# Turning the attention output with DMA transposes instead of on TensorE, with the gate product and the second normalisation moved within the step

**Profiler page.** How to read it: one execution, slowest core, us unless ns; L and a number is a source line. 1 busy time by engine, 2 the same in 40 slices (tenths; PEclk the granted TensorE clock), 3 DMA queues, 4 the chain that set the end, 5 groups by cost and what they waited for, 6 DMA issues and landing times.

```text
span 2930.0 us, 73209 instructions
## 1 busy us (share of the span) xinstructions
PE 2809.9 (96%) x26626; PEld 2144.8 (73%) x26626; DVE 2071.8 (71%) x5461; ACT 1709.2 (58%) x4291; POOL 1799.9 (61%) x2188
## 2 busy tenths in 40 slices
PE   6999999999999999669999999999999999999998
PEld 5888888888888888546776767677676776767676
DVE  5888888888888888646657566665756666575664
ACT  5888888888888888524444444444444444444443
POOL 3666666666666666545655556565555656555564
PEclk9999999999999999889999999999999999999999
DMA  2443333333333333265666667686665666656562
GB/s 72 113 117 91 91 90 87 89 89 91 89 90 91 91 88 88 71 127 111 123 128 115 118 118 120 122 122 128 110 124 114 121 126 118 123 117 124 111 122 32
DMA packets 506300, 308.80 MB, mean 105 GB/s; under 512 B 354508, under 2 KB 454580, under 8 KB 505908
## 3 DMA queue, kind: packets, MB, share of 16 engines
q1 hardware_dynamic: 436820, 221.48, 32.3%
q0 software_dynamic: 69120, 82.62, 19.8%
HBM read 164.67 MB, written 76.02 MB: 82 GB/s over the span
## 4 chain that ended last, share of the span: by engine, by line
PE 53%; DVE 2%; issue 1%; ACT 1%; DMA 1%; POOL 1%; SPq 0%; ACTq 0%; POOLq 0%; DVEq 0%
PE ps_s L735 9%; PE ps_s L737 8%; PE ps_s L736 8%; PE ps_t L737 6%; PE ps_t L735 6%; PE ps_t L736 6%; PE ps_v L737 3%; PE ps_v L735 3%; PE ps_v L736 3%; ACT sb_g L684 1%; PE ps_c L737 1%; PE ps_c L736 1%; PE ps_c L735 1%; DVE sb_h_lo L1233 1%; DVE sb_z L1253 0%
## 5 line engine op out<-in xcount | busy, mean ns | idle before, releaser
L684 ACT ACTIVATE sb_g<-ps_s,sb_b1e 128x512 f32<-128x512 f32 (+1 forms) x768 | 458.7, 602 | 411.5 <-PE ps_s L737 331.7
L583 ACT ACTIVATE sb_xg<-ps_s,sb_mn 128x77 f32<-128x77 f32 x2048 | 469.3, 341 | 161.1 <-DVE sb_mn L1020 158.9
L735 PE MATMUL ps_s<-sb_xT,sb_w_hi 128*128 128x512 f16 (+1 forms) x1536 | 520.7, 339 | 42.0 <-DMA sb_xT<-sb_xg 25.1
L546 POOL DMA_INDIRECT sb_xg<-token_rows,sb_gidx x320 | 363.6, 1136 | 299.5 <-DVE sb_gidx L1214 211.7
L536 POOL DMA_INDIRECT out_x<-sb_y,sb_toki x320 | 507.4, 1585 | 63.4 <-issue 63.4
L736 PE MATMUL ps_s<-sb_xT,sb_w_hi 128*128 128x512 f16 (+1 forms) x1536 | 518.4, 338 | 0.0
L737 PE MATMUL ps_s<-sb_xT,sb_w_lo 128*128 128x512 f16 (+1 forms) x1536 | 518.4, 337 | 0.0
L1233 DVE TENSOR_TENSOR sb_h_lo<-sb_g,sb_h_hi 128x512 f16<-128x512 f32 (+1 forms) x768 | 460.9, 600 | 26.3
L694 ACT ACTIVATE sb_y<-sb_z,sb_eww 128x256 f32<-128x256 f32 x320 | 162.6, 508 | 536.9 <-DVE sb_z L1253 534.2
L460 POOL TENSOR_TENSOR sb_xg<-sb_xg,sb_gp 128x616 f32<-128x616 f32 x256 | 355.3, 1388 | 158.0 <-ACT sb_xg L583 153.3
L735 PE MATMUL ps_t<-sb_w_hi,sb_h_hi 128*128 128x256 f16 x1536 | 418.7, 273 | 0.0
(11 more groups left out here) (174 smaller groups left out, 6709.2 us busy)
## 6 DMA issues: line engine op xcount, KB each, us to landing
sb_w1st<-in_w SPq DMA_DIRECT2D x32, 1024.0 KB, 5.2
sb_w2st<-in_w SPq DMA_DIRECT2D x32, 1024.0 KB, 5.8
sb_xin<-in_x SPq DMA_DIRECT2D x64, 256.0 KB
sb_res<-in_x SPq DMA_DIRECT2D x64, 256.0 KB, 3.2
out_x<-sb_x SPq DMA_DIRECT2D x64, 256.0 KB, 3.2
token_rows<-sb_rows SPq DMA_DIRECT2D x64, 256.0 KB, 2.7
sb_kblk<-sb_kc SPq DMA_DIRECT2D x512, 9.6 KB, 1.9
sb_xg<-token_rows,sb_gidx POOLq DMA_INDIRECT x320, 4.3
```

Source lines behind the costliest of these rows:

```text
L546: pool.indirect_dma_start(xg[:, j, :], None, token_rows, bass.IndirectOffsetOnAxis(gidx[:, par, j:j + 1], 0)).then_inc(gathered[j], 16)
L583: ins = act.activation(ex[:, j % 2, SK * h:SK * h + SK], ps_s[:, h // HB, SK * (h % HB):SK * (h % HB) + SK], ACT.Exp, bias=mn[:, j % 2, h: ...
L684: act.activation(g32[:, f % 2, 0:n], up_bank(f)[:, 0:n], ACT.Gelu, bias=b1e[:, par, f:f + 1], scale=1.0 / WS).then_inc(gelu_done, 1)
L735: pe.matmul(o, a_hi, b_hi, start=first, stop=False)
```

**Starting point.**

| what | value |
|---|---|
| time, median of 3 runs | 2931.94 us (2928.29 to 2937.58) |
| the profiled execution: its time, its span | 2931.82 us, 2930.0 us |
| PE busy, whole span | 2809.9 us (96%) |
| 600 to 900 us (first stage): PE, DVE, ACT, POOL busy | 293.66, 253.38, 244.75, 207.54 us |
| probabilities-times-v matmuls in that stretch (40 a step) | 650 |
| 1200 to 1300 us (end of the first stage, start of the second): PE busy | 51.12 us |
| 1300 to 2000 us (second stage): PE busy | 694.62 us |
| PE waits from 1200 us on: for xT's DMA, for GELU | 25.1 us (once), 14.2 us (33 times) |

**Reference program.**

```python
# x: (64, 256, 256), ctx: (64, 77, 256)
attn = softmax(q @ k.T / sqrt(dh) + neg) * group_prob
out  = (attn @ v).transpose(0, 2, 1, 3).reshape(B, S, 256)
x    = x + out @ wo_k + wo_b
xt   = layernorm(x)
probs = softmax(xt @ gate_w + gate_b)          # top 2 of 32
he   = gelu(xe @ w1[e] + b1[e]); ye = he @ w2[e] + b2[e]
x    = x + weighted sum of ye over the two experts of a row
```

**Patch.** The four TensorE transposes of `att` go away. ScalarE writes its high half and VectorE its low half straight from SBUF into `att16`, and two transposing DMAs from SyncE turn both halves into `aT`. The gate product moves from before to behind the scores of unit 1; the second normalisation moves forward on VectorE, GpSimd and ScalarE; the exponential of the two top logits moves to the next step; GpSimd's scatters are spread. In the second stage the words of the slots are loaded two experts ahead, and their arithmetic comes first in an expert on VectorE.

```diff
 # SyncE
+                c = s.back(2)
+                if c.exists():
+                    sp.wait_ge(att_lo_done, c.n + 1)
+                    if after(c.n):
+                        sp.wait_ge(proj_done, c.n)
+                    for t in range(TT):
+                        sp.dma_start_transpose(out=aT[:, t, :, :], in_=att16[:, t, :]).then_inc(aT_turned, 16)
...
 # GpSimd: the chain ve2, nm2, rs2, nb2 comes ahead of group_probs(b, 1)
...
+                group_probs(b, 1)
+                if e.exists():
+                    scatter(e, K + 1, 1)
...
 # ScalarE, start of the step
-                    act.activation(aT_hi[:, :, :, :].rearrange("p t c q -> p (t c q)"), ps_b[:, :], ACT.Copy).then_inc(aT_hi_done, 1)
...
 # ScalarE, between probs_copy(b, 0) and exp_unit(b, 2); it was behind probs_copy(b, 1)
+                if c.exists():
+                    act.wait_ge(nb2_done, c.n + 1)
...
+                    for t in range(TT):
+                        ins = act.activation(xn2[:, t, :], x1[:, c.par, t, :], ACT.Identity, bias=nb2[:, t:t + 1], scale=rs2[:, t:t + 1])
...
 # ScalarE, behind q_hi
+                if o.exists():
+                    act.wait_ge(norm_done, UNITS * (o.n + 1))
+                    if after(o.n):
+                        act.wait_ge(aT_turned, 16 * TT * o.n)
+                    act.activation(att16[:, :, 0:D], att[:, o.par, :, :], ACT.Copy).then_inc(att_hi_done, 1)
...
 # TensorE
-                    pe.wait_ge(aT_lo_done, c.n + 1)
+                    pe.wait_ge(aT_turned, 16 * TT * (c.n + 1))
...
+                probs_T(b, -1)
+                if b.exists():
+                    scores(b, 1)
                 if d.exists():
                     pe.wait_ge(x2T_turned[d.par], 16 * TT * (d.pair + 1))
...
-                if o.exists():
-                    pe.wait_ge(norm_done, UNITS * (o.n + 1))
-                    if a.exists():
-                        pe.wait_ge(q_lo_done, a.n + 1)
-                    for t in range(TT):
-                        for k in range(DC):
-                            ins = pe.transpose(ps_b[:, P * (DC * t + k):P * (DC * t + k + 1)], att[:, o.par, t, P * k:P * k + P], ident)
-                    ins.then_inc(aT_done, 1)
...
 # VectorE: x1 comes ahead of least(b, 1), its statistics behind inverses(b, 0); behind inverses(b, 2):
+                if o.exists():
+                    dve.wait_ge(att_hi_done, o.n + 1)
+                    dve.tensor_tensor(att16[:, :, D:2 * D], att[:, o.par, :, :], att16[:, :, 0:D], ALU.subtract).then_inc(att_lo_done, 1)
...
 # VectorE, second stage
             def one_expert(e, par, more):
+                if more:
+                    weights_of_rows(e + 1)
```

More of the change, by code:

```diff
@@ L51 @@
 NWORDS = 3
+NW_SLOTS = 3
 WS = 64.0
@@ L191, in moe_kernel @@
         att = sb("att", [P, 2, TT, D])
-        aT_hi = sb("aT_hi", [P, TT, DC, P], F16)
-        aT_lo = sb("aT_lo", [P, TT, DC, P], F16)
+        att16 = sb("att16", [P, TT, 2 * D], F16)
+        aT = sb("aT", [P, TT, 4, P], F16)
         res = sb("res", [P, 2, TT, D])
@@ L220, in moe_kernel @@
         w2_lo = sb("w2_lo", [P, 2, FC, D], F16)
-        words = sb("words", [P, NST, NWORDS])
+        words = sb("words", [P, 2, NST, NWORDS])
         xg = xg_all[:, :].rearrange("p (j w) -> p j w", j=NST)
-        gidx = sb("gidx", [P, 2, NST], I32)
+        gidx = sb("gidx", [P, NW_SLOTS, NST], I32)
         xT = xT_all[:, :].rearrange("p (k q) -> p k q", k=4)
-        toki = sb("toki", [P, 2, NST], I32)
+        toki = sb("toki", [P, NW_SLOTS, NST], I32)
         ew = sb("ew", [P, 4, NST])
-        eww = sb("eww", [P, 2, NST])
+        eww = sb("eww", [P, NW_SLOTS, NST])
         b2in = sb("b2in", [P, D])
@@ L272, in moe_kernel @@
         pv_done, norm_done = sem("pv_done"), sem("norm_done")
-        aT_done, aT_hi_done, aT_lo_done = sem("aT_done"), sem("aT_hi_done"), sem("aT_lo_done")
+        att_hi_done, att_lo_done, aT_turned = sem("att_hi_done"), sem("att_lo_done"), sem("aT_turned")
         proj_done, x1_done = sem("proj_done"), sem("x1_done")
@@ L282, in moe_kernel @@
         slot_done, idx_done, tok_done = sem("slot_done"), sem("idx_done"), sem("tok_done")
-        words_loaded, w1_loaded, w2_loaded = sem("words_loaded"), sem("w1_loaded"), sem("w2_loaded")
+        words_loaded, w1_loaded, w2_loaded = [sem(f"words_loaded{i}") for i in range(2)], sem("w1_loaded"), sem("w2_loaded")
         w1h_done, w1l_done, w2h_done, w2l_done = sem("w1h_done"), sem("w1l_done"), sem("w2h_done"), sem("w2l_done")
@@ L408, in _, with load_words @@
                 sp.wait_ge(x1_stored[par], 16 * NB // 2)
+            def load_words(e):
+                if e < E:
+                    if after(e - 1):
+                        sp.wait_ge(eww_done, e - 1)
+                    sp.dma_start(words[:, e % 2, :, :], words_d[e]).then_inc(words_loaded[e % 2], 16)
             def load_rows(e, g):
@@ L418, in _ @@
                 if e == 0:
-                    sp.dma_start(words[:, :, :], words_d[0]).then_inc(words_loaded, 16)
+                    load_words(0)
+                    load_words(1)
                     for g in range(len(GROUPS)):
@@ L425, in _ @@
                 sp.wait_ge(w2l_done, e)
-                sp.wait_ge(eww_done, e)
                 sp.dma_start(w2st[:, :, :], w2_d[e]).then_inc(w2_loaded, 16)
                 sp.dma_start(b2in[:, :], b2_d[e]).then_inc(b2_loaded, 16)
-                sp.dma_start(words[:, :, :], words_d[e]).then_inc(words_loaded, 16)
+                load_words(e + 1)
                 for g in range(len(GROUPS)):
@@ L462, in group_probs, with scatter @@
                                    bcast(gp[:, bb.par, (j % UNITS) // DC, :], 1, HC), ALU.mult).then_inc(mult_done, 1)
-            def scatter(e, t):
-                for k in range(K):
-                    n = K * t + k
+            def scatter(e, first, count):
+                for n in range(first, first + count):
+                    t = n // K
                     pool.indirect_dma_start(
@@ L482, in one_step @@
                 if e.exists():
-                    scatter(e, 0)
+                    scatter(e, 0, K)
                 if a.exists():
@@ L497, in one_step @@
                 if e.exists():
-                    scatter(e, 1)
-                group_probs(b, 1)
+                    scatter(e, K, 1)
                 if c.exists():
@@ L535, in add_tile @@
                 pool.tensor_tensor(spare[:, j:j + 1], spare[:, NST:NST + 1], spare[:, NST + 1:NST + 2], ALU.add).then_inc(carried, 1)
-                pool.indirect_dma_start(out, bass.IndirectOffsetOnAxis(toki[0:n, par, j:j + 1], 0), y[0:n, i, :], None,
+                pool.indirect_dma_start(out, bass.IndirectOffsetOnAxis(toki[0:n, e % NW_SLOTS, j:j + 1], 0), y[0:n, i, :], None,
                                         compute_op=ALU.add).then_inc(added[i], 16)
@@ L546, in gather_rows @@
                         pool.indirect_dma_start(xg[:, j, :], None, token_rows,
-                                                bass.IndirectOffsetOnAxis(gidx[:, par, j:j + 1], 0)).then_inc(gathered[j], 16)
+                                                bass.IndirectOffsetOnAxis(gidx[:, e % NW_SLOTS, j:j + 1], 0)).then_inc(gathered[j], 16)
             def one_expert(e, par):
@@ L598, in one_step @@
             def one_step(s):
[L599 to L604, removed]
-                    act.activation(aT_hi[:, :, :, :].rearrange("p t c q -> p (t c q)"), ps_b[:, :], ACT.Copy).then_inc(aT_hi_done, 1)
+                a, b, c, e, o = s, s.back(1), s.back(3), s.back(5), s.back(2)
+                if e.exists():
+                    act.wait_ge(top_done, e.n + 1)
+                    if after(e.n - 1):
+                        act.wait_ge(scattered[e.par], 16 * TT * K * e.pair)
+                    for t in range(TT):
+                        ins = act.activation(wrd[:, e.par, t, 1:2], top[:, t, 0:1], ACT.Exp, bias=top[:, t, 1:2], scale=-1.0)
+                    ins.then_inc(edl_done, 1)
                 probs_copy(b, -2)
@@ L639, in one_step @@
                 probs_copy(b, 0)
+                if c.exists():
+                    act.wait_ge(nb2_done, c.n + 1)
+                    if after(c.n):
+                        act.wait_ge(row_lo_done, c.n)
+                    for t in range(TT):
+                        ins = act.activation(xn2[:, t, :], x1[:, c.par, t, :], ACT.Identity, bias=nb2[:, t:t + 1], scale=rs2[:, t:t + 1])
+                    ins.then_inc(xn2_done, 1)
                 if b.exists():
@@ L648, in one_step @@
                                    scale=1.0 / WS).then_inc(q_hi_done, 1)
-                probs_copy(b, 1)
[L650 to L653, removed]
-                    for t in range(TT):
-                        ins = act.activation(wrd[:, d.par, t, 1:2], top[:, t, 0:1], ACT.Exp, bias=top[:, t, 1:2], scale=-1.0)
-                    ins.then_inc(edl_done, 1)
-                if c.exists():
[L659 to L664, removed]
+                if o.exists():
```

(74 more changed lines are left out.)

**Outcome.** Change in run time: -0.21%.

The changed kernel took 2925.18 us (median of 12 runs, 2922.95 to 2929.83) against 2931.88 us before (12 runs): a ratio of 0.9979, 95% interval 0.9970 to 0.9988. It is faster by 0.2%, some 7 us, where 33 us were forecast.

What follows compares the result with a forecast made beforehand. TensorE was taken to bound both stages. 2932 - 38 (transposes) - 3 (gate) + 8 (loop) + 3 (drain) - 3 (gathers) = about 2899 us, range 2872 to 2930 us.

Steps and rivals of the forecast that it cites:

- The transposes cost 0.66 us a step on TensorE, of which 0.6 should go, 38 us.: First stage, TensorE: removing the four attention-output transposes saves about 0.6 of 0.66 us a step, 38 us over 64 steps.
- ScalarE and VectorE do the same amount of work as before, from SBUF instead of PSUM.: First stage: writing the attention output's halves from SBUF adds no work on ScalarE or VectorE; no time charged.
- the loop of scores, least and exponentials: First stage, one pair of banks: 3.94 us a unit, 15.8 us a step, below the 18.5 us step.
- I give back 8 us to the loop.: First stage: ScalarE delays enter the loop, the second normalisation making unit 2's exponentials about 0.3 us late; costs 8 us.
- unit 3's exponentials come free of the normalisation: First stage, ScalarE: the normalisation no longer precedes unit 3's exponentials, an offset to unit 2's delay; no separate size.
- The DMAs stay off the path: First stage: two added transposing DMAs a step, issued near 708.5, land well before the next output product near 714.5.
- the drain gets longer by 3 us: End of first stage: a DMA's latency replaces TensorE's transposes, lengthening the drain by about 3 us.
- The moved gate saves 3 us.: First stage, TensorE: moving the gate removes small waits for x2T, some 0.05 us a step, 3 us.
- Earlier gathers save 3 us in the second stage.: Second stage, bound by TensorE (busy 694.62 of 700 us): earlier gathers may save 3 us.
- ScalarE waits for nb2 in every step: First stage, before unit 2's exponentials: late nb2 adds 0.8 us a step; kernel near 2945 us; slower given 0.10.

**Why the prediction was wrong.**

**The main cause.** In the changed kernel VectorE's comparison of four elements runs into GpSimd's multiplication of the probabilities (1.38 us) in nearly every step and is held to its end: 1.33 us instead of 0.17. This delays the product behind it that empties the bank ps_v, for which TensorE waits (31.6 us in the first stage, 1.0 us before), and the sums and the least, which the exponentials wait for and TensorE behind them (19.2 us instead of 5.0). It costs 1.0 us a step, as much as the rest of the change gave. The whole kernel was still 7 us faster because an unrelated part of the change, in the second stage, won 10 us. With the comparison's operands in PSUM, and nothing else changed, the changed kernel took 2883.6 us instead of 2925.2 and its step 17.46 us instead of 18.45; the same edit in the kernel before changed nothing (ratio 1.0003).

**"The transposes cost 0.66 us a step on TensorE, of which 0.6 should go, 38 us."** The direction was right and the size too small: with the collision taken away the step is 1.0 us shorter than before, 18.46 to 17.46 us. The 0.66 us were counted from the end of the product before, which overlaps with what follows. From start to start the product and the transposes took 1.95 us before, and the product alone takes 1.13 us in the kernel without the collision, so the transposes cost 0.82 us; the rest of the 1.0 us was not isolated. None of it arrived: the median step stayed at 18.45 us.

**"ScalarE and VectorE do the same amount of work as before, from SBUF instead of PSUM."** This is the step that failed. The operations are the same, their durations are not: VectorE was busy 274 of 300 us instead of 253, with 0.44 us a step more for the low half (0.68 to 1.12 us) and 1.16 us more for the comparison. The low half now reads two operands in SBUF, and did so during another of GpSimd's multiplications. What the Trainium skill says, "SBUF — State Buffer", section "Who interferes with whom", is that two SBUF inputs on VectorE contend with a GpSimd instruction that reads SBUF while at most one outside the two-port modes does not; the traces agree, with 0.68 us for the old form from PSUM and 1.12 us for the new one beside a multiplication. The new form is not dearer by itself: moved to where no multiplication ran, it took 0.68 us too. And its hold alone did not make the step long: it still took 1.11 us with the comparison's operands in PSUM, where the step was 17.46 us. I read the loop of scores, least and exponentials as 15.8 us against a step of 18.5 and counted 2.7 us of room, but looked only at waits through semaphores. A hold inside an instruction is no wait in the profile: it counts as busy.

**"I give back 8 us to the loop."** The price was put on the wrong thing. The second normalisation, now ahead of unit 2's exponentials, was to make them 0.3 us late. It did not: it ended at 654.60, least, which they need anyway, at 654.62, and they started at 654.66 (the timeline of after, ScalarE, then VectorE):

```profile
653.50 1.10 ACT L663 ACTIVATE sb_xn<-sb_x,sb_nb,sb_rs 128x256 f32<-128x256 f32 x2
654.66 1.84 ACT L598 ACTIVATE sb_xg<-ps_s,sb_mn 128x77 f32<-128x77 f32 x8
```

```profile
653.82 0.80 DVE L1025 TENSOR_REDUCE sb_mn<-ps_s 128x8 f32<-128x616 f32 x1
```

What was lost instead was all of the gain, to the held comparison. The prediction had named as a help that unit 3's exponentials come free of the normalisation, and this helped to bring the collision about. VectorE's comparison ran 0.54 us ahead of GpSimd's multiplication before. With the change the exponentials of unit 3 start 0.03 us behind the end of their least instead of 0.68 (0.27 with the normalisation put back; the rest of this shift was not isolated), and the multiplication came with them, 0.08 us ahead of the comparison. Putting ScalarE's second normalisation back freed the comparison (0.17 us in all 64 steps) and the kernel still took 2923.5 us, because the addition of two SBUF tiles three instructions later was held instead (1.20 us). Making the low half later, with the comparison's operands already in PSUM, put the hold on a cast of two elements (1.16 us) and gave 2928.2 us. Of the four arrangements only the one in which nothing at this place was hit was fast.

**"The DMAs stay off the path", and "the drain gets longer by 3 us".** Right for the usual step as it was, which stayed at 18.42 us without them (with the collision gone TensorE did wait for them, 19.1 us in all in the first stage), and for the drain, which grew by 2.0 us in the profiled executions. But 3 us for all that the new DMAs cost was too little: leaving them out took 8 us off (2917.3 us), part of it in one long step after the load of the first expert's weights, which had gone from 20.0 to 25.9 us and went to 23.3. The rest of that step was not isolated.

**"The moved gate saves 3 us."** Right as far as TensorE's waits go: between 180 and 1190 us they were 2.7 us for x2T before and none after.

**"Earlier gathers save 3 us in the second stage."** The right part of the change, mis-sized (11 us), and won in another way. That part alone, in the kernel before, took 2921.8 us against 2932.3. TensorE's wait for the first gathered rows did not shrink (25.1 us before, 25.5 us after). 6 us lie in the first expert, where VectorE stood still for the slot words in the middle of the hidden layer (the timeline of before), so that TensorE's longest wait for a GELU was 4.0 us, and is 0.3 us after:

```profile
1284.31 0.17 DVE L1214 TENSOR_SCALAR sb_gidx<-sb_words 128x10 int32<-128x10 f32 x1 [4.04 <-DMA sb_words<-slot_table]
```

and 5 us in the other thirty, 51.52 to 51.36 us each. By the difference the change without this part would have been slower by about 3 us; it was not run so.

**"ScalarE waits for nb2 in every step"**, the way to the other side: it did not happen: ScalarE's only waits for nb2 after the change are three in the drain, 13.8 us in all (5.4 us before). The gain was lost in another way.

**What to carry to other kernels.**

Where VectorE and GpSimd both work from SBUF, an order of work that is short of a collision by half a microsecond is a lucky one: before moving anything, look in the timeline for each long GpSimd instruction and what VectorE has beside it, and compare mean durations per instruction before and after, since a held instruction looks busy and not idle. The repair that worked here was not to move the instruction but to keep its operands in PSUM, in a part of a bank that was free; both moves that were tried only chose the next victim. And a change in several parts is worth splitting: here one part won 10 us, and all the others, among them the one that it was made for, lost some 3.

**What the runs showed of the hardware.**

- The hold reaches the smallest instructions: a cast of two elements took 1.16 us (0.15 where it was free), a comparison of four 1.33 us, an addition of four 1.20 us, each to within 0.03 us of the end of a GpSimd multiplication of 1.38 us (1.70 in the case of the cast).
- It goes both ways: the multiplication took 1.70 us instead of 1.38 when it began inside a VectorE subtraction with two inputs in SBUF, and in the changed kernel GpSimd's conversion of the mask, begun inside VectorE's low half, took 0.65 us instead of 0.32.
- VectorE instructions with one of two inputs in PSUM ran beside the multiplication at their usual 0.15 us (comparison kept in PSUM) and 0.28 us (second normalisation put back), and a sum with its one input of 616 elements in SBUF at its usual 0.79 us.
- With the collision gone the new DMAs come into sight: TensorE then waited 19.1 us in all for the turned attention output in the first stage, instead of 8.4 us in the changed kernel as it was, and the mean step was 17.81 us against a median of 17.46.
